# Post-norm transformer block on one core: a loop body of four batches instead of one, with its waits at first use, and a new order at the first FFN tiles

### What does this kernel compute?

```python
def attn(x, w_qkv):                       # 16 heads of 32
    q, k, v = split_heads(x @ w_qkv)
    probs = softmax(q @ k.T / sqrt(512))
    return merge_heads(probs @ v)

def fp4_linear(x, w):                     # blocks of 16 along the last dimension
    return einsum('bsk,nk->bsn', fp4_quant_dequant(x), fp4_quant_dequant(w))

def ffn(x, w_gate, w_up, w_down):         # 512 -> 1408 -> 512
    return fp4_linear(silu(fp4_linear(x, w_gate)) * fp4_linear(x, w_up), w_down)

x = layernorm(x + attn(x, w_qkv))
x = layernorm(x + ffn(x, w_gate, w_up, w_down))
```

### Which lines change?

The loop runs twice over a body of four batches. Semaphore counts go on from batch to batch inside a body, so the barrier and the clearing stand between batches 4 and 5 and at the end only. Each buffer that a batch takes over from the one before has a wait of its own at its first use. At the start of a batch inside a body SP issues the stack DMAs ahead of the loads of x. In addition:

- the products of the accumulated probabilities with ones ("sum") and the two transposes behind them come one step later in each unit;
- at the end of attention the first half of a projection of v is ahead of the last two value products;
- for the first FFN tile DVE quantises h in three chunks rather than in one piece, and it quantises x of the second tile ahead of the gate products;
- in the first block the store of the prepared down weights is issued behind all weight loads.

The core of the diff:

```diff
+BATCHES = 4
+STEPS = UNITS * TILES
-SUM_STEP, SUM_T_STEP, CTX_STEP = 1, 2, 3
-ADD_TILE, ADD_TILE_LAST = 3, 2
+SUM_STEP, SUM_T_STEP, CTX_STEP = 2, 3, 4
+ADD_TILE, ADD_TILE_LAST = 4, 3
...
-    return ([("sum", UNITS - 1, 0), ("neg", UNITS, 0)] + v[0:2] + [("xhT", 0, 0)] + v[2:] + [("sumT", UNITS - 1, 0)],
-            [("ctx", UNITS - 1, 0)])
+    return of_batch(b, (v[0:2], [("sum", UNITS - 1, 0), ("xhT", 0, 0), ("neg", UNITS, 0)] + v[2:]
+                        + [("sumT", UNITS - 1, 0)], [("ctx", UNITS - 1, 0)]))
...
-        with nc.Fori(0, B) as b:
+        with nc.Fori(0, B // BATCHES) as n_loop:
             with nc.Block() as block:
                 @block.sync
...
-                    load_x(x_next, 0)
-                    load_x(x_next, 1)
-                    for name in STACKS:
-                        stack(1, name)
+                    def units(b, x_next):
+                        if b > 0:
+                            sp.wait_ge(y_done, TILES * b)
+                        for name in STACKS:
+                            stack(GROUPS * b + 1, name)
+                        if b > 0:
+                            for par in range(2):
+                                sp.wait_ge(stored[par], 16 * TILES // 2 * b)
+                        load_x(x_next, TILES * b)
+                        load_x(x_next, TILES * b + 1)
...
# gpsimd
+                    def ones_rows(b):
+                        if b > 0:
+                            pool.wait_ge(y_done, TILES * b)
+                            pool.wait_ge(rstd_done, len(norms) * b)
+                        nc.gpsimd.memset(ks[1][STACK:STACK_M, :, :], 1.0).then_inc(ones_done, 1)
+                        pool.wait_ge(ones_done, b + 1)
...
# scalar
-                        if s >= BUFS and hd % 2 == 0:
+                        if s % STEPS >= BUFS and hd % 2 == 0:
                             probs_free(s - BUFS, hd // 2)
+                        elif s >= STEPS and hd == 0:
+                            act.wait_ge(y_done, TILES * (s // STEPS))
...
# vector
-                    maxima_transposed(UNITS)
-                    low_x(0)
-                    reciprocals(UNITS - 1)
-                    context_out(UNITS - 1)
-                    for i in range(TILES - 1):
...
+                    def tiles(b):
+                        at, last = TILES * b, UNITS * (b + 1) - 1
+                        low_x(at)
+                        maxima_transposed(last + 1)
+                        reciprocals(last)
+                        first_moments(at + 2)
+                        quantise_x(at + 1)
+                        context_out(last)
+                        for c in range(len(CHUNKS)):
+                            gated(at, c)
+                            if c == 1:
+                                low_x(at + 1)
+                            dve.wait_ge(h_done, len(CHUNKS) * at + c + 1)
+                            quantise_h(at, chunk_cols(c))
+                        for i in range(at + 1, at + TILES - 1):
...
# tensor
-                        if e >= SLOTS:
+                        if e % (GROUP * STEPS) >= SLOTS:
                             pe.wait_ge(exp_done, e - SLOTS + 1)
+                        elif e >= GROUP * STEPS:
+                            pe.wait_ge(h_done, len(CHUNKS) * TILES * (u // UNITS))
...
-                    weigh(len(steps) - 2)
-                    weigh(len(steps) - 1)
-
+                        run(first_jobs(b)[0])
+                        weigh(last - 1)
+                        weigh(last)
...
+                    for b in range(BATCHES):
+                        units(b)
+                        tiles(b)
```

More of the change, by code:

```diff
@@ L93, with pool_sums, of_batch @@
 SCORES_AT, VALUES_AT = (0, 1, 3, 4), 2
-SUM_STEP, SUM_T_STEP, CTX_STEP = 1, 2, 3
-ADD_TILE, ADD_TILE_LAST = 3, 2
+SUM_STEP, SUM_T_STEP, CTX_STEP = 2, 3, 4
+ADD_TILE, ADD_TILE_LAST = 4, 3
 LN_MOMENTS, LN_SCALE = 5, 6
 X_TURNS = [(UNITS - 3, t) for t in range(1, TILES)] + [(UNITS - 2, 0)]
+def pool_sums(u):
+    return POOL_SUMS[u % UNITS]
+PER_BATCH = {"xT": TILES, "xhT": TILES, "hT": TILES, "max": UNITS, "neg": UNITS, "sum": UNITS, "sumT": UNITS, "ctx": UNITS}
+def of_batch(b, places):
+    return tuple([(kind, a + b * PER_BATCH.get(kind, GROUPS), j) for kind, a, j in place] for place in places)
 def quarters(g, j):
@@ L183, with __init__ @@
 class Ring:
-    def __init__(self, jobs, ffn, slots, ffn_slots, first_qk, first_v, first_unit):
+    def __init__(self, batches, slots, ffn_slots, first_qk, first_v, first_unit):
         self.number, self.slot, self.before = {}, {}, {}
         self.first_qk, self.first_v, self.first_unit = first_qk, first_v, first_unit
[L191 to L210, removed]
+        turn, held, last_in, self.last_in = deque(range(slots)), None, {}, []
+        for b, (jobs, ffn) in enumerate(batches):
+            if b > 0:
+                turn.appendleft(slots - 1)
+                turn.append(ffn_slots)
+                last_in[slots - 1], last_in[ffn_slots] = ("gate", b - 1, 0), ("y", b - 1, 0)
+            for n, (kind, a, j) in enumerate(jobs + ffn):
+                if n == len(jobs):
+                    turn = deque(slot for slot in turn if slot < ffn_slots)
+                    self.last_in.append(dict(last_in))
+                if kind in ("proj1", "proj2"):
+                    continue
+                if kind == "proj3":
+                    self.number["proj", a, j] = len(self.number)
+                    turn.append(held)
+                    continue
+                job = ("proj" if kind == "proj0" else kind, a, j)
+                slot = turn.popleft()
+                self.slot[job], self.before[job] = slot, last_in.get(slot)
+                last_in[slot] = job
+                if kind == "proj0":
+                    held = slot
+                else:
+                    self.number[job] = len(self.number)
+                    turn.append(slot)
@@ L434, in sums_done @@
         def sums_done(u, t, i):
-            return 2 * (sum(POOL_SUMS[:u]) + t - 1) + i + 1
+            return 2 * (sum(pool_sums(v) for v in range(u)) + t - 1) + i + 1
         norms = [("x", 0), ("x", 1)]
@@ L634, in do @@
                     which, half = QK_PARTS[j]
[L635 to L638, removed]
+                    if a % GROUPS == 0 and j <= 1 and first == 0:
+                        pe.wait_ge(xT_done, TILES * (a // GROUPS - 1) + TILES // 2 * (j + 1))
                     c = which * H + a % GROUPS * P
@@ L1034, in load_down @@
-                    def load_down(c):
+                    def units(b, x_next):
[8 more added lines that the diff above has]
+                        load_x(x_next, TILES * b + 1)
+                        def load_turn(t):
+                            sp.wait_ge(ring_full, ring.full(("xT", TILES * b + t - 2, 0)))
+                            load_x(x_next, TILES * b + t)
+                        for u in range(UNITS):
+                            g, used = GROUPS * b + u // 2 + 1, GROUP * TILES * (UNITS * b + u)
+                            turns = [t + 2 for t, (turn_u, _) in enumerate(X_TURNS) if turn_u == u and t + 2 < TILES]
+                            if u == UNITS - 2:
+                                for t in turns:
+                                    load_turn(t)
+                            if u >= 2 and u % 2 == 0:
+                                for name in STACKS if u < UNITS - 2 else STACKS[0:2]:
+                                    stack(g, name, used)
+                            if u == UNITS - 1:
+                                stack(g, STACKS[2])
+                            if u == UNITS - 3:
+                                for t in turns[:-1]:
+                                    load_turn(t)
+                            stack_maxima(UNITS * b + u + 1)
+                            if u == UNITS - 3:
+                                load_turn(turns[-1])
@@ L1053, in _, with tiles, keep_x, store @@
[L1053 to L1064, removed]
+                    def tiles(b, x_next, out_b):
+                        def keep_x(i):
+                            sp.wait_ge(x1_done, TILES * b + i + 1)
+                            sp.dma_start(x[:, i, :], x_next[:, i, :]).then_inc(x_kept, 16)
+                        def store(i):
+                            sp.wait_ge(o_done, TILES * b + i + 1)
+                            sp.dma_start(out_b[:, i, :], x1[:, i % 4, :]).then_inc(stored[i % 2], 16)
+                        keep_x(0)
+                        for c in range(len(CHUNKS)):
+                            load_down(b, c)
+                        for i in range(TILES):
+                            if i + 1 < TILES:
+                                keep_x(i + 1)
+                            if i >= 2:
+                                store(i - 2)
+                        store(TILES - 2)
+                        store(TILES - 1)
@@ L1085, in sum_probs @@
```

(148 more changed lines are left out.)

374 lines of the change are left out of this document (136 added, 238 removed).

### Where does the old version spend its time?

The page is one execution under the profiler, slowest core; times in us unless marked ns, Lnnn a source line. Parts: engine busy times, 40 slices in busy tenths (PEclk is TensorE's granted clock), DMA queues, the critical chain, the costliest instruction groups (busy, mean ns, idle before and its releaser), DMA issues. The chain is left out here.

```text
span 4029.1 us, 61264 instructions
## 1 busy us (share of the span) xinstructions
PE 3757.5 (93%) x22658; PEld 1726.6 (43%) x22853; DVE 3034.4 (75%) x4931; ACT 1711.7 (42%) x3085; POOL 2231.5 (55%) x1419
## 2 busy tenths in 40 slices
PE   3599999999999999999999999999999999999999
PEld 2243454334543445343444335433454344534344
DVE  9877787677866688667877778767786668866787
ACT  2166423653246622555226542356323552255522
POOL 1288523984258832687228852398425883268722
PEclk9699999999999999999999999999999999999999
DMA  4211101011011110101101110101101111011110
GB/s 164 79 35 33 53 22 36 17 42 47 24 30 29 36 45 19 40 26 33 48 24 36 33 53 19 38 17 41 48 24 31 29 36 45 19 38 27 33 48 22
DMA packets 106593, 152.83 MB, mean 38 GB/s; under 512 B 28176, under 2 KB 55568, under 8 KB 106128
## 3 DMA queue, kind: packets, MB, share of 16 engines
q1 hardware_dynamic: 106256, 148.49, 11.9%
HBM read 76.28 MB, written 19.66 MB: 24 GB/s over the span
## 5 line engine op out<-in xcount | busy, mean ns | idle before, releaser
L570 DVE TENSOR_REDUCE mx<-R 128x1 f32<-128x512 f32 x2080 | 1332.1, 685 | 567.3 <-PE R L662 561.0
L1191 ACT ACTIVATE arena<-SC 128x512 f32<-128x512 f32 x1344 | 747.8, 603 | 337.7 <-PE SC L1437 335.7
L1508 PE MATMUL SC<-wgu,split 128*128 128x512 f16 (+1 forms) x3456 | 715.9, 361 | 11.3 <-DVE split L1335 11.3
L1090 POOL TENSOR_TENSOR wd<-wd,arena 128x1024 f32<-128x1024 f32 x208 | 485.8, 2359 | 23.7 <-ACT arena L1191 22.6
L1116 POOL TENSOR_TENSOR arena<-arena,sc_h 128x704 f32<-128x704 bf16 (+2 forms) x136 | 176.1, 1312 | 577.0 <-DVE arena L495 577.0
L1508 PEld LDWEIGHTS SC<-wgu,split 128*128 128x128 f16 x3456 | 337.4, 98 | 345.6 <-DVE split L1335 13.2
L1191 ACT ACTIVATE wd<-SC 128x512 f32<-128x512 f32 x704 | 401.4, 604 | 195.9 <-PE SC L1437 185.6
L662 PE MATMUL R<-ks_even,qs_even 96*128 96x512 bf16 x1056 | 400.8, 395 | 57.1 <-issue 43.0
L1232 ACT ACTIVATE arena<-SC,gain 128x512 f32<-128x512 f32 (+1 forms) x192 | 125.0, 651 | 769.6 <-PE R L1508 396.2
L642 PE MATMUL R<-xT,wqkv 128*128 128x512 bf16 x1501 | 395.4, 381 | 28.9 <-DVE xT L557 14.8
L662 PE MATMUL R<-arena 96*128 96x512 bf16 x1024 | 373.8, 381 | 14.6 <-DVE xT L557 8.8
(11 more groups left out here) (138 smaller groups left out, 5332.1 us busy)
## 6 DMA issues: line engine op xcount, KB each, us to landing
x<-n_L_attn_embeddings_dram SPq DMA_DIRECT2D x136, 256.0 KB, 2.8
wd<-wd_kept SPq DMA_DIRECT2D x32, 512.0 KB, 5.1
out_dram<-x SPq DMA_DIRECT2D x64, 256.0 KB, 2.0
ks_even<-split SPq DMA_DIRECT2D x204, 64.0 KB, 2.0
qs_even<-split SPq DMA_DIRECT2D x408, 32.0 KB, 1.8
arena<-split SPq DMA_DIRECT2D x192, 64.0 KB, 2.0
arena<-split SPq DMA_DIRECT2D x384, 32.0 KB, 1.8
wd<-wd_kept SPq DMA_DIRECT2D x16, 384.0 KB, 6.9
```

The lines of the kernel that those rows point to most:

```text
L570: nc.vector.reduce_max(mx[:, j:j + 1], ring_of(ring, job)[:, :], AX_X).then_inc(max_done, 1)
L1090: nc.gpsimd.tensor_tensor(acc[u % 2][i], first, probs_of(s)[:, hs, :], ALU.add).then_inc(pool_sum, 1)
L1191: nc.scalar.activation(probs_of(s)[:, hd, :], SC[e % SLOTS][:, :], ACT.Exp, scale=SCALE).then_inc(exp_done, 1)
L1508: last = nc.tensor.matmul(GU[kk % 2][which][:, 0:w], xhT[i % 2][:, part_x * KH + k, :], wgu[:, part_w * KH + k, which * I + first:which * ...
```

### What were the times without the change?

| what | value |
|---|---|
| time, median of 3 | 4034.84 us |
| profiled execution, its own time | 4030.72 us |
| its span | 4029.1 us |
| mean granted clock of TensorE | 0.985 |
| PE busy | 3757.5 us, 93% |
| DVE busy | 3034.4 us, 75% |
| POOL busy | 2231.5 us, 55% |
| ACT busy | 1711.7 us, 42% |

### Did it help?

Faster: a run takes 2.7% less time than it did.

The changed kernel takes 3924.08 us (median of 4 runs, 3922.93 to 3925.0) against 4034.53 us before (4 runs beside it). The ratio is 0.9727, with a 95% interval of 0.971 to 0.9743. It is 110 us faster. 3960 us were predicted, with a range down to 3942 us, so the direction was right and the gain was half as large again as forecast (75 us).

A forecast was written before the change was run, and what follows sets the result against it. The prediction took TensorE to bound the kernel. It summed 49 us at the seams and 26 us on the way into the FFN to 75 us, so 4034.8 us became 3960 us, between 3942 and 3994 us.

The forecast's parts named there:

- the seams: Between batches: 6.2 us idle and 3.0 us slow clock each; six of seven become program order, saving 8.2 us each, 49 us.
- the way into the FFN: TensorE's waits for last exponentials, second x tile and first quantised h: 3.3 of 4.2 us saved per batch, 26 us.
- TensorE bounds the kernel: Whole kernel: TensorE is busy for 93% of the span, with short waits inside a batch.
- the 1 us left for leftovers: At a seam: 1 us for the projection's last copy and subtraction, a table load and the GpSimd memset.
- The later sums: In attention: sums of the probabilities one step later, counted as saving nothing.
- The moved weight store: In the first block: store of the down weights issued behind the weight loads, counted as saving nothing.
- The strongest way to the other side: At six seams: late stack DMAs, copies and memset starve TensorE at half clock, 4045 us; slower by over 0.2%: chance 0.04.

### Why the time fell by more than was predicted

The measured outcome, 110 us less at 3924.1 us, has two main causes of nearly the same size. The barriers between batches are one: with a body of one batch and all else of the change the kernel took 3966.8 us, so the merged body is worth 43 us (39 us between the profiled executions). The order of the first FFN tile is the other: with that tile's old order on TensorE, VectorE and GpSimd the kernel took 3965.0 us, so it is worth 41 us. The rest is smaller: 8 us for the sums of the probabilities one step later (3932.4 us with them early again), and 12.5 us for the half projection ahead of the last value products and the weight store behind the loads together (3936.6 us with both put back). These put-backs add up to 104 us of the 110. The remaining 6 us are not assigned to a part.

The forecast of 3960 us was 36 us too high. By stretch, 49 us were forecast for the seams and the profile shows 47 us; 26 us for the way into the FFN against 43 us; nothing for the middle of attention against 12 us; and nothing for the first block against 6 us. With the FFN term alone at its measured size the forecast would have been 3943 us, so the two terms put at nothing make up most of what is left.

**TensorE bounds the kernel.** Right. Its busy time fell only from 3757.5 to 3744.5 us while the span fell by 107.8 us: what went was mostly idle time, and some time at the lower clock.

**A seam costs 6.2 us of idle time and 3.0 us of slow clock, and 8.2 us come back at each of six, 49 us.** Nearly right. The stretch across a seam, from the last down product to the first transposed maxima, went from 41.2 to 33.4 us in the mean, 7.8 us, and six of them give 47 us. The one seam that the 6.2 and 3.0 us were read from was the dearest of the seven (42.0 us), and the 1 us left for leftovers was too much: TensorE waits once for 0.53 us, and starts at the full clock. What was missed is that the merged body takes some of it back. In batches 3 and 7 the first of the products from which the next batch's first row maxima are taken waits 1.1 and 1.2 us for a DMA that lays out its queries, where it waits 0.3 to 0.4 us in the six others. The clock falls behind that wait, and each of the two batches loses 2.4 us. With the body of one batch these two losses are gone. The twelve DMAs took longer to issue, 8.18 us in batch 3 and 7.47 us in batch 2:

```profile
1342.26 8.18 SPq L547 DMA_DIRECT2D qs_even<-split  x12
878.30 7.47 SPq L547 DMA_DIRECT2D qs_even<-split  x12
```

One of the issues in batch 3 took 1.3 us where the median is 0.59 us. Why was not found.

**The way into the FFN gives 3.3 us a batch, 26 us.** This is the step that failed most, in its size: three waits of 4.2 us in all were to go, less 0.9 us for more work on VectorE. The FFN stretch alone, from the first gate product to the last down product, went from 192.6 to 187.6 us, 5.1 us in every batch or 41 us in all, and the wait of 1.2 us for the last exponentials, which the 3.3 us were to cover as well, lies ahead of that stretch. It is gone too, and saved 0.9 us in six batches (41.3 to 40.4 us from the seventh transposed maxima to the first gate product; the other two are those of the late DMA). Two errors made the term small. The list of TensorE's waits was read over a stretch that ended at 506.0 us, and the next wait of TensorE, 1.4 us for the third tile of x, ended at 506.01 us. It belongs to the same chain: VectorE quantises h of the first tile in one long piece, x of the third tile stands behind that piece, and so TensorE waits for both. With h in one piece and all else of the change the two waits came back (1.9 and 1.4 us) and the kernel took 3954.0 us, 30 us more. The early quantisation of the second tile of x, with TensorE's transposes of it one pair of products earlier, has no run of its own; the difference to 41 us leaves it about 11 us. The second error was to take 0.9 us a batch off because chunks put more instructions on VectorE. VectorE has more instructions after the change (5075 against 4931) and less busy time (3024.0 against 3034.4 us), and in the changed first tile TensorE waits for nobody. The last 0.8 us of the 5.1 us is TensorE's own busy time, which fell together with the waits.

**The later sums count as nothing.** Wrong, by 8 to 12 us, and the zero had no reason beside it. The middle of attention, from the first to the seventh transposed maxima, took 1.4 us a batch less, and putting the sums one step earlier brought 11.5 us back there and cost 8 us in the total. Of the 1.4 us one wait of 0.46 us for GpSimd's sum is a part. Most of the rest is busy time: one step later the ones products stand directly ahead of the value products, and the two together take 3.57 us to the next bf16 product where apart they take 3.71 us, and one more change of kind costs about 0.1 us: 0.24 us in all for each sum, an estimate from two such places. That reading is from the timelines; no run separates it from the step.

**The moved weight store counts as nothing.** Wrong, by 6 us, and again without a reason. The store moves 2816 KB and stood ahead of the last loads of the up weights in the same order of issue. VectorE waited 6.5 us for a load behind it, in a stretch of the first block in which it is otherwise busy almost throughout (19.05 of the 20 us from 120 to 140 us in the changed kernel). Behind the loads the store no longer holds it up (0.2 us), and with the store put back the first block ended 5.6 us later.

**The strongest way to the other side, stacks, copies and memset late at every seam with the clock held at half, at 4045 us.** It did not come, and 4045 us was not added up from its terms. The first 7 us behind the first seam ran at a granted clock of 1.00. The memset (652.85 to 656.36 us) and most of the copies ran beside the last projections, which end at 657.5 us. A late DMA did come, but at the other end of attention and in two batches only.

### What carries over to other kernels?

To price an order at the head of a stage, read TensorE's waits until they have really stopped: a wait just past the window was as large as the ones inside it. Cut the timeline at fixed marks before and after and compare busy time too, since 0.8 us of the 5.1 us in the FFN stretch, and most of the 1.4 us in the middle of attention, is in no list of waits. When one engine's long piece is cut into chunks, look for everything that stands behind that piece in its order, since each of those waits goes too. A large store belongs behind the loads that somebody waits for, and an order that is moved on one engine has to be moved on all of them: the old order of VectorE and GpSimd under the new place of TensorE's transposes cost 16 us more (3981.2 us) than the old order on all three (3965.0 us).

### What did the hardware show that was not expected?

Gaps of about the same length do not always cost the same, since the granted clock falls behind some of them and not behind others. In the kernel before, waits of 1.4 to 1.6 us in the first tile left it at 1.00 (windows behind the first and the second of them; stretch, length, busy of PE, PEld, DVE, ACT and POOL, clock, DMA share, GB/s):

```profile
487.00:490.00 3.00, 2.42 (x12) 1.12 (x13) 2.97 (x5) 0.28 (x1) 0.85 (x3) 1.00 0.00 0
499.60:502.00 2.40, 2.33 (x16) 1.64 (x17) 2.26 (x5) 0.60 (x1) 1.27 (x1) 1.00 0.00 0
```

In the changed kernel's batch 3 it fell behind a wait of 0.42 us and one of 1.09 us, with 0.9 us of products between them. In batch 2, where the second wait is 0.33 us, it did not. The windows of that place in batch 3:

```profile
1349.00:1351.00 2.00, 1.25 (x5) 0.27 (x3) 1.15 (x3) 2.00 (x5) 2.00 (x2) 1.00 0.18 49
1351.00:1352.00 1.00, 0.14 (x1) 0.13 (x2) 0.00 (x0) 0.80 (x2) 1.00 (x1) 1.00 0.14 37
1352.00:1353.00 1.00, 1.00 (x14) 0.71 (x12) 0.69 (x1) 0.00 (x0) 1.00 (x2) 0.92 0.03 5
1353.00:1354.00 1.00, 1.00 (x5) 0.20 (x8) 0.68 (x1) 0.00 (x0) 1.00 (x1) 0.50 0.24 65
1354.00:1355.00 1.00, 1.00 (x12) 0.28 (x8) 0.01 (x1) 0.00 (x0) 0.47 (x1) 0.50 0.18 49
1355.00:1356.00 1.00, 1.00 (x12) 0.12 (x4) 0.00 (x0) 0.00 (x0) 0.00 (x0) 0.50 0.18 49
1356.00:1357.00 1.00, 1.00 (x6) 0.21 (x3) 0.00 (x0) 0.30 (x1) 0.00 (x0) 0.87 0.23 65
```

The clock is at 0.50 for more than 3 us, with TensorE busy again all the while: that is 1.2 GHz, the lower of its two levels, and it makes a wait that is 0.7 us longer than in the other batches cost 2.4 us. With VectorE's and GpSimd's old order under the new place of the transposes, the same wait of 2.2 us stood in every batch, and the clock fell behind it in two of eight batches. These are windows of that kernel behind the wait in batch 1 and behind the one in batch 2:

```profile
476.00:480.00 4.00, 4.00 (x16) 2.19 (x17) 0.69 (x1) 0.60 (x1) 0.00 (x0) 0.57 0.00 1
948.00:952.00 4.00, 4.00 (x26) 2.61 (x27) 0.69 (x1) 0.60 (x1) 0.00 (x0) 1.00 0.00 1
```

Each fall added 1.7 us to the FFN stretch (196.1 against 194.4 us). With the half projection put back behind the value products as well, it fell in five of eight. The Trainium skill's page "TensorE: Matmul & The Clock Gate", Part 1, names two states of this clock, 1.2 and 2.4 GHz, and says that the number of slow matmuls at a start varies from run to run of one kernel. The windows above agree on the two levels (0.50 and 1.00). On the second point the seams of the kernel before show a like spread within one run: 40.4 to 42.0 us for the same work, with idle times of 6.0 to 6.3 us.
